# Where the absolute sums of W_fc are taken, and how many pieces of W_proj each gate tile quantises

**Profile.** The page is one execution under the profiler, slowest core; times in us unless marked ns, Lnnn a source line. Parts: engine busy times, 40 slices in busy tenths (PEclk is TensorE's granted clock), DMA queues, the critical chain, the costliest instruction groups (busy, mean ns, idle before and its releaser), DMA issues.

```text
span 1408.9 us, 18440 instructions; the slowest of 8 cores (1401.1 to 1408.9 us)
## 1 busy us (share of the span) xinstructions
PE 1262.0 (90%) x6180; PEld 545.2 (39%) x6180; DVE 861.7 (61%) x1555; ACT 745.8 (53%) x1153; POOL 9.3 (1%) x20
## 2 busy tenths in 40 slices
PE   2724776887999999999999999999999999999998
PEld 0201232433434444444434443444444443444443
DVE  4588776776366765568266745676457736666333
ACT  2777955762547634672638444763557354761320
POOL 2000000000000000000000000000000000000000
PEclk8866897898999999999999999999999999999999
DMA  9943764253100120002000220013000210000001
GB/s 186 315 157 110 228 200 134 88 146 75 39 1 9 46 68 1 1 23 76 22 1 8 60 53 1 1 37 84 1 0 21 63 38 1 8 24 30 1 23 38
DMA packets 32780, 85.11 MB, mean 60 GB/s; under 512 B 4016, under 2 KB 4016, under 8 KB 32688
## 3 DMA queue, kind: packets, MB, share of 16 engines
q1 hardware_dynamic: 30384, 79.74, 19.3%
q0 software_dynamic: 2304, 4.20, 2.0%
HBM read 71.34 MB, written 16.78 MB: 63 GB/s over the span
## 4 chain that ended last, share of the span: by engine, by line
PE 71%; ACT 10%; DVE 9%; issue 7%; DMA 1%; DVEq 0%; SPq 0%; ACTq 0%
PE gp L404 26%; PE pY L536 26%; PE gp L289 13%; ACT qi L606 2%; PE pS L429 1%; ACT gp L307 1%; PE pY L224 1%; PE pY L225 1%; DVE gsq_f L420 1%; PE pQ L429 1%; ACT t_a L311 1%; DVE acc L589 1%; ACT g_f L414 1%; ACT t_a L314 1%; DVE ln L273 1%
## 5 line engine op out<-in xcount | busy, mean ns | idle before, releaser
L536 PE MATMUL pY<-g_f,wp_f 128*128 128x512 bf16 x2048 | 462.5, 384 | 23.1 <-DVE cw L772 23.0
L404 PE MATMUL gp<-ln,wfc_f 128*128 128x512 bf16 x2048 | 467.9, 384 | 3.0 <-DVE wfc_f L608 3.0
L414 ACT ACTIVATE g_f<-gp 128x512 bf16<-128x512 f32 x256 | 152.0, 596 | 388.5 <-PE gp L404 385.4
L536 PEld LDWEIGHTS pY<-g_f,wp_f 128*128 128x128 fp8e4 x2048 | 201.0, 98 | 274.3 <-issue 40.7
L404 PEld LDWEIGHTS gp<-ln,wfc_f 128*128 128x128 fp8e4 x2048 | 198.6, 99 | 259.6 <-issue 32.7
L420 DVE TENSOR_TENSOR gsq_f<-g_f 128x512 bf16<-128x512 bf16 x256 | 108.6, 424 | 240.2 <-ACT g_f L414 239.7
L289 PE MATMUL gp<-ln,wr_q 128*128 128x512 bf16 x512 | 128.6, 391 | 23.9 <-DVE ln L273 12.1
L289 PE MATMUL gp<-ln,wi_q 128*128 128x512 bf16 x512 | 125.9, 391 | 2.0 <-DVE t_q L332 2.0
L301 ACT ACTIVATE gp<-gp 128x1024 f32<-128x1024 f32 x64 | 64.5, 1007 | 87.1 <-PE gp L289 87.1
L459 DVE TENSOR_SCALAR g_f<-g_f,lnw_pp 128x512 bf16<-128x512 bf16 x256 | 86.9, 347 | 24.3 <-PE pQ L429 24.3
L289 PEld LDWEIGHTS gp<-ln,wr_q 128*128 128x128 bf16 x512 | 50.3, 100 | 92.9 <-issue 38.0
(11 more groups left out here) (114 smaller groups left out, 1003.8 us busy)
## 6 DMA issues: line engine op xcount, KB each, us to landing
wp_f<-wp SPq DMA_DIRECT2D x41, 512.0 KB, 5.1
y<-xb SPq DMA_DIRECT2D x64, 256.0 KB, 2.8
xb<-x SPq DMA_DIRECT2D x48, 256.0 KB, 4.0
ln<-wp SPq DMA_DIRECT2D x10, 512.0 KB, 5.2
xb<-x SPq DMA_DIRECT2D x8, 512.0 KB, 5.8
wfc_f<-wfc SPq DMA_DIRECT2D x8, 512.0 KB, 19.2
g_f<-wfc SPq DMA_DIRECT2D x8, 512.0 KB, 18.6
wp_f<-wfc SPq DMA_DIRECT2D x8, 512.0 KB, 18.8
```

The lines of the kernel that those rows point to most:

```text
L404: fn = lambda E, d=d: E.matmul(bank(h % 4), wfc_q[:, h * D + d * 128:h * D + (d + 1) * 128], ch(ln[k % 2], d), start=(d == 0), stop=(d == ...
L414: gelu_tok[(k, h)] = p.op("scalar", lambda E: E.activation(ch(g_sb, h), bank(h % 4), AF.Gelu))
L536: fn = lambda E, kh=kh: E.matmul(pY[b][:, :], wp_q[:, (d * NH + kh) * 128:(d * NH + kh + 1) * 128], ch(g_sb, kh), start=(kh == 0), stop=(k ...
```

**Starting point.**

| what | before |
|---|---|
| median of 3 runs | 1411.16 us |
| the profiled execution | 1410.44 us |
| span of its slowest core | 1408.9 us |
| spans of its 8 cores | 1401.1 to 1408.9 us |
| TensorE matmul busy | 1262.0 us (90%) |
| VectorE busy | 861.7 us (61%) |
| ScalarE busy | 745.8 us (53%) |
| the chain that ended last | PE 71%, ACT 10%, DVE 9%, issue 7%, DMA 1% |

**Reference program.**

```python
def absmean(W):
    gamma = mean(abs(W)) + 1e-6
    Ws = W / gamma
    return sign(Ws) * minimum(round(abs(Ws)), 1)      # -1, 0 or 1

def gated_scan(x):                                    # x: [16, 2048, 1024]
    r = sigmoid(x @ W_r.T); i = sigmoid(x @ W_i.T)
    log_a = 8 * r * log_sigmoid(lambd)
    a = exp(log_a)
    b = sqrt(maximum(1 - exp(2 * log_a), 0)) * (i * x)
    return scan(h[t] = a[t] * h[t-1] + b[t])

def ffn(x):
    h = gelu(x @ absmean(W_fc).T)                     # W_fc: [4096, 1024]
    return layernorm(h, ln_w, ln_b) @ absmean(W_proj).T   # W_proj: [1024, 4096]

x = x + gated_scan(layernorm(x))
y = x + ffn(layernorm(x))
```

**Modification.** During gate tiles 3 to 7 of the first super-tile the absolute sums of W_fc tiles 0 to 13 are now taken, nine on VectorE and five on ScalarE; tile 14 follows on ScalarE before the row statistics. ScalarE's element-wise output, which nobody reads, goes to the two PSUM banks `pY`, now one tensor `yp`. After the normalisation 13 tiles are left for ScalarE and 4 for VectorE. In the second gates, each `weights_step(n)`, n = 0 to 7, quantises pieces 4n to 4n+3, and the two calls behind the gates are gone.

```diff
--- before.py
+++ after.py
@@ -122,7 +122,8 @@
     cst = sb("cst", [128, 2], F32)
 
     gp = es.enter_context(nc.psum_tensor("gp", [128, 4 * T], F32))
-    pY = [es.enter_context(nc.psum_tensor(f"pY{j}", [128, T], F32)) for j in range(2)]
+    yp = es.enter_context(nc.psum_tensor("yp", [128, 2 * T], F32))
+    pY = [yp[:, 0:T], yp[:, T:2 * T]]
     pS = es.enter_context(nc.psum_tensor("pS", [128, T], F32))
     pQ = es.enter_context(nc.psum_tensor("pQ", [128, T], F32))
 
@@ -626,28 +627,52 @@
         apply_ln(0, c, 1)
 
     fc_abs = {}
+
+    def fc_abs_dve(h):
+        fc_abs[h] = abs_dve(place(FC_PLACE[h]), fc_tile[h], h)
+
+    act_abs = []
+
+    def fc_abs_act(h, junk):
+
+        if len(act_abs) >= 2:
+            p.wait("scalar", act_abs[-2])
+        fc_abs[h] = abs_act(place(FC_PLACE[h]), fc_tile[h], h, junk)
+        act_abs.append(fc_abs[h])
+
+    DURING_GATES = {3: ((0,), (1,)), 4: ((2, 3), (4,)), 5: ((5, 6), (7,)), 6: ((8, 9), (10,)), 7: ((11, 12), (13,))}
     prep2 = {}
     for e in range(ND):
         gate_step(0, e, prep2, copy_on="vector")
-        if e >= 3:
-            fc_abs[e - 3] = abs_dve(place(FC_PLACE[e - 3]), fc_tile[e - 3], e - 3)
+        if e in DURING_GATES:
+            on_dve, on_act = DURING_GATES[e]
+            for h in on_dve:
+                fc_abs_dve(h)
+            for h in on_act:
+                if not act_abs:
+                    p.wait("scalar", *y_free[0], *y_free[1])
+                if act_abs:
+                    p.wait("scalar", act_abs[-1])
+                fc_abs_act(h, yp[:, :])
     tail_stat(prep2, 5)
     gate_tail(0, prep2, "vector")
     tail_stat(prep2, 6)
     st2 = tail_stat(prep2, 7)
-    r2 = rows_a(st2, pS, pQ, s_free, D, rs_t, mb_t, applied)
+    p.wait("scalar", act_abs[-1])
+    fc_abs_act(14, yp[:, :])
+    y_free[0] = y_free[1] = [fc_abs[14]]
+    v2 = rows_var(st2, pS, pQ, s_free, D, rs_t, mb_t, applied)
+    r2 = rows_rs(v2, rs_t)
     rows_b(r2, rs_t, mb_t)
     for c in range(ND):
         apply_ln(0, c, 2)
     p.wait("scalar", x1_tok[(0, 7)])
-    for h in range(5, 23):
-        if h >= 7:
-            p.wait("scalar", fc_abs[h - 2])
-        fc_abs[h] = abs_act(place(FC_PLACE[h]), fc_tile[h], h, (t_a, t_q)[h % 2][:, :])
-    p.wait("scalar", fc_abs[21], fc_abs[22])
-    for h in range(23, NH):
-        fc_abs[h] = abs_dve(place(FC_PLACE[h]), fc_tile[h], h)
-    p.wait("tensor", fc_abs[22], fc_abs[NH - 1])
+    for h in range(15, 28):
+        fc_abs_act(h, (t_a, t_q)[h % 2][:, :])
+    p.wait("scalar", fc_abs[26], fc_abs[27])
+    for h in range(28, NH):
+        fc_abs_dve(h)
+    p.wait("tensor", fc_abs[27], fc_abs[NH - 1])
     tok_inv_fc = total_to_inv(0, 0)
 
 
@@ -782,14 +807,8 @@
         if n == 0:
             slot_read["Q0"] = [st3_tok[(0, NH - 1)]]
             wp_reloads()
-            for i in range(8):
-                wp_quant(i)
-        elif n < 8:
-            wp_quant(6 + 2 * n)
-            wp_quant(7 + 2 * n)
-        else:
-            for i in range(22 + (n - 8) * 5, min(NH, 27 + (n - 8) * 5)):
-                wp_quant(i)
+        for i in range(4 * n, 4 * n + 4):
+            wp_quant(i)
 
 
     def half(k, n):
@@ -861,7 +880,6 @@
                 cw_out((e - 1) // 2, out3["cw"])
             if e in (4, 6):
                 evac(0, (e - 4) // 2)
-        weights_step(8)
         half(0, 6)
         half(0, 7)
         evac(0, 2)
@@ -877,7 +895,6 @@
         tail_stat(prep2, 6)
         y_part(k - 1, 4, 9, 20)
         if k == 1:
-            weights_step(9)
             cw_out(5, cw_mm(5))
         st2 = tail_stat(prep2, 7)
         y_part(k - 1, 4, 20, NH)
```

**Predicted.** Element-wise engines were taken to set the pace in both gates, with TensorE nearly gapless from about 340 us; sums net about 0, rhythm -11.4 - 2 - 3.5 + 7 + 3, about -7 us, giving 1404 us, between 1395 and 1412 us.

**Outcome.** The kernel needs nearly the same time, 0.27% less.

| | before | with the change |
|---|---|---|
| median | 1411.22 us (10 runs) | 1407.39 us (10 runs) |
| ratio | | 0.9973, 95% interval 0.9963 to 0.9983 |
| the profiled execution | 1410.44 us | 1406.31 us |
| span of its slowest core | 1408.9 us | 1404.8 us |
| spans of its 8 cores | 1401.1 to 1408.9 us | 1399.6 to 1404.8 us |

What follows compares the result with a forecast made beforehand.

Steps and rivals of the forecast that it cites:

- net about 0: First half, W_fc sums moved into the first gates: 5.7 us less after them, 5.5 to 6.5 us back inside them.
- The saving: Between second normalisation and first quantisation: five absolute sums leave VectorE's run, 5.7 us less.
- The price: First gates: four or five tiles about 1.1 us longer, tile 14's sum alone before the row statistics; 5.5 to 6.5 us back.
- -11.4 - 2 - 3.5 + 7 + 3: Second gates: idleness gone, clock, fewer quantisations in front, more inside the tiles, last piece's reload; about -7 us.
- The first term: Second gates, ahead of the first tile: four fewer quantisations give 3 to 4 us.
- The second: Second gates, tiles 1 to 7: about ten more quantisations, eight on ScalarE, only partly in idle time; about 7 us back.
- The third: End of second gates: TensorE's wait removed, 11.4 us of idleness and about 2 us for the clock; last reload costs 3 us.
- The other side: Second gates: tiles grow by 2 us, reloads waited for inside, TensorE's clock drops; 14 us and more, about 1416 us.

**Why the prediction was right in its time and wrong in its two halves.**

It gave 1404 us, 7 us less, with a range of 1395 to 1412 us; the kernel took 1407.39 us, 3.8 us less. The direction and the range held. The sum behind it did not: it put the whole gain into the new rhythm in which the pieces of W_proj are quantised, and nothing into the new places of the W_fc sums. The chip shows it the other way round. That the time still fell into the range is luck: one half was priced too high and the other too low.

**The main cause of the gain is the move of the W_fc sums.** With that part alone the kernel took 1407.13 us, ratio 0.9966 (0.9953 to 0.9978), 4.8 us less than before, which is the whole gain of the change. The new rhythm alone took 1410.43 us, ratio 0.9992 (0.9982 to 1.0001), which is no effect clear of noise.

**The sums: "net about 0".** The saving was sized right: 5.7 us expected between the second normalisation and the first quantisation. In the traces the stretch from the row statistics to the first quantisation went from 27.41 to 21.77 us, 5.6 us less. The price was sized too high. Four or five gate tiles were to grow by 1.1 us each and the sum of tile 14 to cost one more, 5.5 to 6.5 us. The row statistics came only 4.0 us later: the exponentials of gate tiles 2 and 7 moved apart by 3.4 us, and the rest, with the last sums, cost 0.7 us. ScalarE before, then after, both on core 3 (idle time before an instruction stands in brackets):

```profile
74.62 1.01 ACT L301 ACTIVATE gp<-gp 128x1024 f32<-128x1024 f32 x1
...
79.61 0.63 ACT L327 ACTIVATE t_q<-t_q 128x512 f32<-128x512 f32 x1 [0.37 <-DVE carry L354]
80.14 1.01 ACT L301 ACTIVATE gp<-gp 128x1024 f32<-128x1024 f32 x1
...
93.20 0.60 ACT L231 ACTIVATE mb_t<-pS 128x512 f32<-128x512 f32 x1 [1.54 <-PE pQ L225]
```

```profile
70.69 1.00 ACT L302 ACTIVATE gp<-gp 128x1024 f32<-128x1024 f32 x1
...
75.54 0.63 ACT L328 ACTIVATE t_q<-t_q 128x512 f32<-128x512 f32 x1 [0.37 <-DVE carry L355]
76.07 1.01 ACT L586 ACTIVATE yp<-xb 128x1024 f32<-128x1024 f32 x1
...
77.11 1.00 ACT L302 ACTIVATE gp<-gp 128x1024 f32<-128x1024 f32 x1
...
95.94 1.01 ACT L586 ACTIVATE yp<-xb 128x1024 f32<-128x1024 f32 x1
...
97.29 0.60 ACT L232 ACTIVATE mb_t<-pS 128x512 f32<-128x512 f32 x1 [0.21 <-PE pQ L226]
```

A gate tile took 5.52 us before (from one L301 to the next) and takes 6.42 us now, 0.9 us more, although each of the two engines got over 1 us more to do: the new sums run side by side, so the tile pays for one of them and not for two, as the prediction said. The sum of tile 14, priced at 1 us of its own, went into a wait of 1.54 us that ScalarE had before the row statistics, of which 0.21 us are left.

The first W_fc quantisation comes 1.6 us earlier with the change (1.3 us with the sums alone). With a single sum left out of the kernel before, 1.14 us of work, the ratio was 0.9988 (0.9979 to 0.9997), which is 0.4 to 3.0 us; that fits a start carried to the end one to one, and excludes that a small shift alone gives 4 us.

That accounts for 1.3 to 1.6 us, but the sums alone measured 4.8 us (3.1 to 6.6 us by the interval). Part of the rest goes with TensorE's clock. On the same chip the time at 1.2 GHz was 115.5 us per core with the sums alone (five executions) and 120.2 us before (fourteen). Among the 112 core records of the kernel before on that chip, 1 us more at 1.2 GHz went with about 0.4 us more of span, so 4.7 us less is worth, as an estimate, some 2 us. The traced execution of the sums alone shows none of this: it had 121 us at 1.2 GHz and a mean span of 1404.9 us, while the other four had 1401.1 us on average. The Trainium skill, in "TensorE: Matmul & The Clock Gate", section "Terms", puts the penalty at the throttled time times the share of pulses held back. By that rule 4.7 us at half clock are an estimate of 2.4 us. As it stands the rule can't hold for every stretch of this kernel: here is one of the kernel before, core 6, in which TensorE had no matmul at all while its clock (the figure before the last two) was 0.50.

```profile
100.00:110.00 10.00, 0.00 (x0) 0.00 (x0) 9.37 (x14) 10.00 (x21) 0.00 (x0) 0.50 0.00 1
```

The new rhythm alone had the same 115.5 us at half clock, and yet its cores took only 0.3 us less on average than before (1406.7 against 1407.0 us). Its trace shows longer waits of TensorE, told below, that can have eaten the difference. With 1.3 us and 2 us the sums come to 3.3 us, inside the interval but 1.5 us short of what was measured; why the half-clock time is shorter with them, and where the rest arises, is open.

**The rhythm of W_proj: "-11.4 - 2 - 3.5 + 7 + 3".** Term by term, from the traces of before, of the change, and of the new rhythm alone (start times, median of the cores):

| term | predicted | with the change | rhythm alone |
|---|---|---|---|
| scale to gate tile 1: four pieces fewer in front | -3 to -4 | -4.5 | -4.5 |
| gate tile 1 to 7: more pieces inside | +7 | +8.7 | +10.2 |
| gate tile 7 to the fifth output group: wait and clock gone, reload of the last piece added | -11.4 - 2 + 3 = -10.4 | -5.0 | -4.8 |
| sum | -7 | -0.9 | +0.9 |
| scale to the last GELU of the second super-tile | | -2.0 | -0.2 |

The first term is right. The second was miscounted: the prediction put about ten more pieces into tiles 1 to 7, eight of them on ScalarE, but these tiles also take the four that left tile 0, which makes fourteen (28 instead of 14), ten on ScalarE; it measured 8.7 us, not 7. The third failed. The prediction took the idleness of one stretch, 11.4 us between 300 and 340 us, for something that goes with its cause. The wait of 9.65 us at the end of the second gates did go; but TensorE waits in this stage for a 0.15 us copy that VectorE makes behind everything else of its gate tile, and the pieces that had delayed it behind the gates now delay the same copy inside them. All waits of TensorE over 1 us between 222 and 348 us came to 25.5 us before, 26.7 us with the change and 29.7 us with the rhythm alone (median of the cores). At gate tile 7 the wait grew from 4.4 to about 9.5 us, two waits of 2.7 and 2.9 to 4.6 us are new, and the one after tile 1 grew from 7.5 to between 9.3 and 11.0 us. Against these stand the 6.6 to 9.9 us at the end and 3.0 to 3.4 us at the first tile that are gone.

Two runs show this mechanism. With the last piece taken out of gate tile 7 and set behind the copy, the wait there fell to 5.1 us and the kernel took 1404.39 us, ratio 0.9948 against 0.9973 with the change, 3.5 us less; the prediction had called the reload of that piece a cost of 3 us, and this was right. With the copy moved ahead of VectorE's gate work the kernel took 1404.73 us, ratio 0.9940, 4.7 us less than with the change, although another wait of 6.5 us, for the addition of an output group, took part of what was won. (By the medians, which were not taken side by side, the two are 3.0 and 2.7 us.) The page "TensorE: Matmul & The Clock Gate" of the Trainium skill, section "Architectural detail: the array is 16× 32×32, not 1× 128×128", calls the queues of VectorE and ScalarE strictly first in, first out. The trace agrees: the matmuls for the copy ended at about 300.9 us and it ran at 309.60 us, while VectorE stood idle for 2.33 us for the reload of a piece that is not needed before the eighth output group.

**Whether two pieces fewer in the late tiles would be better than none behind is open.** Four pieces in tiles 0 to 2, two in the later ones and ten behind the gates, beside the new sums, took 1405.93 us; the interval of its ratio overlaps with that of the change and with that of the sums alone. In the traces its stretch from the scale to the last GELU is 1.8 us shorter than with the change. That the rhythm's gain sits in its front is not shown.

**The other side** that the prediction named, every gate tile longer by 2 us and TensorE's clock lower there, for 1416 us, came true in part: tiles 1 to 7 of the second gates grew by 1.5 us each on average (8.7 us over six steps), and between 260 and 300 us the granted clock was 0.91 where it had been 1.00. It was paid from the waits that went.

**What to carry to other kernels.**

An idle stretch is worth its length only if what ends it goes away; here one engine waited for a tiny copy in another engine's in-order queue, and moving the work in that queue moved the idleness with it. Ask for each such wait what stands ahead of the releasing instruction, and whether it must. Work laid on two engines side by side costs the step about the length of one share, and work laid where its engine waits for another costs next to nothing: measure the step, don't add up busy times. And runs that were not timed side by side are compared by their ratios to a kernel that was timed beside each: here the medians alone would have nearly halved one effect.

**What the runs showed of the hardware.**

A wait of TensorE costs more than its length, and in the two places compared here the extra was the same for a short and for a long one. After waits of 4.4 us (before) and 8.6 us (with the change) the next 32 matmuls of 512 columns took 9.74 and 9.87 us, and 16 of them at full clock took 3.62 us, so either wait added some 2.5 us:

```profile
301.75 9.74 PE L536 MATMUL pY<-g_f,wp_f 128*128 128x512 bf16 x32 [4.36 <-DVE cw L772]
```

Windows of the kernel with the change around the wait from 301.3 to 309.9 us; the column after the five engines is the granted clock:

```profile
303.00:306.00 3.00, 0.00 (x0) 0.00 (x0) 1.92 (x3) 1.71 (x4) 0.00 (x0) 0.89 0.02 7
306.00:309.90 3.90, 0.00 (x0) 0.03 (x1) 3.45 (x8) 0.75 (x2) 0.00 (x0) 0.50 0.00 2
309.90:313.00 3.10, 3.10 (x8) 1.14 (x9) 2.23 (x4) 1.55 (x3) 0.00 (x0) 0.50 0.00 0
313.00:316.00 3.00, 3.00 (x10) 1.04 (x8) 0.00 (x0) 0.00 (x0) 0.00 (x0) 0.57 0.53 175
316.00:320.00 4.00, 4.00 (x34) 2.00 (x33) 0.00 (x0) 0.00 (x0) 0.00 (x0) 1.00 0.01 4
```

The clock fell to 1.2 GHz while TensorE stood idle and came back while it was busy again. In all eight traces, on every core, it then stayed at the full level from about 350 us until the last 5 us; what the clock costs here, it costs almost all before that. The spans of one kernel also differ with it: of the core records of the kernel before on both chips, those with 112 to 116 us at half clock had a mean span of 1403.6 us, those with 120 to 124 us one of 1408.0 us. A change of 4 us can therefore not be read from one execution of either kernel.

ScalarE's absolute sum of a 128x1024 tile takes 1.04 us from its start to that of the next instruction, and VectorE's 1.14 us (eight in 9.10 us). Whether ScalarE's unread output went to PSUM or to SBUF made no difference to this (69.65 to 70.69 us in the kernel with the change, 96.52 to 97.56 us before, both core 3).
